# GpSimd's statements behind the image softmax, SyncE's transfers in a new order: a cross-attention kernel on one core

**Profiler page.** One profiled execution on the slowest core, in us unless ns is written; L12 is line 12 of the kernel. 1 busy time (PEld: TensorE's weight loads), 2 busy tenths in 40 slices (PEclk: granted clock), 3 DMA queues, 4 the chain that ended last, 5 costly groups with the idle time before them and its releaser, 6 DMA issues.

```text
span 211.7 us, 6123 instructions
## 1 busy us (share of the span) xinstructions
PE 200.3 (95%) x1541; PEld 185.6 (88%) x1541; DVE 182.2 (86%) x1139; ACT 171.8 (81%) x563; POOL 159.6 (75%) x268
## 2 busy tenths in 40 slices
PE   8897999999899999999999999999999999997984
PEld 8776989989799998999899998899898989896972
DVE  4646788899988999899999999898998899989793
ACT  2639989899789888989789888989888898987721
POOL 6138516449897998969896989879798969898770
PEclk9999999999999999999999999999999999999999
DMA  5746357859688876989697868788786958550101
GB/s 139 172 142 155 76 156 151 233 102 261 144 244 212 218 200 141 255 214 257 139 263 183 230 178 206 207 195 228 149 240 146 265 131 241 111 163 2 46 5 46
DMA packets 48557, 36.25 MB, mean 171 GB/s; under 512 B 7857, under 2 KB 42250, under 8 KB 48522
## 3 DMA queue, kind: packets, MB, share of 16 engines
q1 hardware_dynamic: 47882, 35.43, 65.9%
q10 hardware_dynamic: 640, 0.43, 0.8%
HBM read 14.75 MB, written 5.37 MB: 95 GB/s over the span
## 4 chain that ended last, share of the span: by engine, by line
POOL 40%; PE 29%; issue 11%; ACT 11%; DVE 6%; POOLq 0%; ACTq 0%; DVEq 0%
POOL rnorm L625 15%; POOL ip_prod L374 6%; PE probsT_ps L1170 4%; ACT probs L789 4%; POOL ip_half L379 4%; PE main_ps L1188 4%; PE main_ps L1190 4%; PE pa L1067 4%; PE score_ps L1216 3%; ACT probsT L737 2%; PE main_ps L1072 2%; PE pb L1258 2%; POOL text L575 2%; PE pb L1159 2%; DVE junk L912 2%
## 5 line engine op out<-in xcount | busy, mean ns | idle before, releaser
L789 ACT ACTIVATE probs<-score_ps,negmax 128x124 f32<-128x124 f32 x320 | 90.1, 375 | 2.6 <-DVE negmax L963 2.5
L912 DVE CUSTOM_DVE_ANT_0 junk<-main_ps,probs 128x124 f32<-128x124 f32 x320 | 78.2, 281 | 7.6 <-PE main_ps L1190 5.8
L1188 PE MATMUL main_ps<-main_rhs,probsT 124*128 124x137 f32 x320 | 65.9, 287 | 0.8 <-DVE small L914 0.6
L1190 PE MATMUL main_ps<-main_rhs,probsT 124*128 124x137 f32 x320 | 63.3, 279 | 0.0
L737 ACT ACTIVATE probsT<-probsT_ps 124x512 f32<-124x512 f32 x80 | 48.3, 603 | 12.4 <-PE probsT_ps L1170 12.0
L625 POOL TENSOR_TENSOR rnorm<-clamped,exponent 128x20 f32<-128x20 f32 x15 | 53.2, 3545 | 1.5 <-DVE clamped L897 1.5
L963 DVE TENSOR_REDUCE negmax<-score_ps 128x4 f32<-128x496 f32 x80 | 53.1, 664 | 0.0
L1188 PEld LDWEIGHTS main_ps<-main_rhs,probsT 124*128 124x128 f32 x320 | 48.6, 190 | 3.4 <-issue 2.0
L1190 PEld LDWEIGHTS main_ps<-main_rhs,probsT 124*128 124x128 f32 x320 | 48.8, 188 | 0.0
L1170 PE MATMUL probsT_ps<-ident_sb,probs 128*124 128x128 f32 x320 | 47.9, 272 | 0.0
L1170 PEld LDWEIGHTS probsT_ps<-ident_sb,probs 128*124 128x124 f32 x320 | 39.5, 138 | 6.5
(11 more groups left out here) (177 smaller groups left out, 298.3 us busy)
## 6 DMA issues: line engine op xcount, KB each, us to landing
main_rhs<-g_stage SPq DMA_DIRECT2D x16, 660.0 KB, 4.4
k_diag<-k_stack SPq DMA_DIRECT2D x60, 80.0 KB, 2.6
vrep<-vip_d SPq DMA_DIRECT2D x13, 320.0 KB, 4.2
q_d<-qT_split SPq DMA_DIRECT2D x12, 320.0 KB, 4.9
q_stack<-q_d SPq DMA_DIRECT2D x12, 320.0 KB, 3.7
ctxT_sb<-ctxT SPq DMA_DIRECT2D x16, 124.0 KB, 3.9
xq_sb<-xq SPq DMA_DIRECT2D x6, 256.0 KB, 4.5
xn_sb<-xn SPq DMA_DIRECT2D x15, 80.0 KB, 3.5
```

Of the source, the lines that this page charges most:

```text
L789: last = act.activation(probs[p][:, h, :], score_ps[(p * G + g) % 2][:, j * TOK:j * TOK + T], ACT.Exp, bias=negmax[p][:, h:h + 1])
L912: dve.tensor_tensor_reduce(junk[:, 2 * r + a, :], u, probs[wb][:, h, :], 1.0, 0.0, ALU.mult, ALU.add, norm2[wb][:, h:h + 1])
L1188: pe.matmul(main_ps[r][:, 0:MAIN], probsT[mp][:, 2 * r, :], blk[:, RW - MAIN:RW], start=True, stop=True)
L1190: pe.matmul(main_ps[r][:, MAIN:2 * MAIN], probsT[mp][:, 2 * r + 1, :], blk[:, 0:MAIN], start=True, stop=True).then_inc(s_main, 1)
```

**Timings so far.**

| what | value |
|---|---|
| time, median of 3 runs (range) | 213.9 us (213.51 to 215.6) |
| profiled execution: time, span | 213.54 us, 211.7 us |
| busy: PE, PEld, DVE, ACT, POOL | 95%, 88%, 86%, 81%, 75% |
| granted TensorE clock over the span | 1.0 of full speed |
| DMA: moved, queue 1's share of 16 engines | 36.25 MB, 65.9% |
| chain that ended last: POOL, PE, issue, ACT, DVE | 40%, 29%, 11%, 11%, 6% |

**Task.**

```python
q = heads(x @ W_q); k_t = heads(text @ W_k); v_t = heads(text @ W_v)
probs_t = softmax(q k_t^T * Dh**-0.5)
text_out = probs_t v_t
attn_scores = q k_ip^T * Dh**-0.5
qsem = l2norm(probs_t @ text)             # per head, 128 x 256
sem  = qsem @ l2norm(ip)^T                # 128 x 4 per head
probs_ip = softmax(attn_scores + 0.5 * sem) * spatial_mask
out = (text_out + probs_ip v_ip) @ W_out + b_out + x
```

**Change tried.** GpSimd: `ip_stage` and the context columns, which stood ahead of `centred`, and the residue of the inputs (`xq_residue`, windows 1, 3, 5, 7 and 9), which stood between `centred` and the image sums, now all stand behind the image sums `ip_exp_half` and `ipsum`. SyncE: the load of `q_stack` goes first in the window; the loads of `xq` and `vrep` go ahead of that of `xn`; the output store is issued one window later, ahead of the spreading of `g_stage`, where it waited at the window's end for that window's `out_sb`. The last of these stores moves behind the windows.

```diff
--- before.py
+++ after.py
@@ -422,7 +422,13 @@
 
             def window(b, p, i, w):
                 n = 1 - p
-                if has(w) and has(w, ahead=2):
+                if has(w, ahead=1) and w + 1 >= OLD:
+
+                    wait(sp, s_q_store[n], 16 * (i + p - 1))
+                    wait(sp, s_scores, G * b)
+                    sp.dma_start(q_stack[n][:, :, :].bitcast(F32),
+                                 q_d[b + 1].rearrange("g r s -> r g s")).then_inc(s_q_load[n], 16)
+                if has(w, ahead=2):
 
                     wait(sp, s_ctx_mm, b + 1)
                     wait(sp, s_v_mm, b - 1)
@@ -432,26 +438,19 @@
                 if w + 2 < OLD:
                     wait(sp, s_q_mm, b + 1)
                     sp.dma_start(xT_sb[p][:, :, :], xT[b + 2]).then_inc(s_xT_in[p], 16)
-                if has(w, ahead=1) and w + 1 >= OLD:
-
-                    wait(sp, s_q_store[n], 16 * (i + p - 1))
-                    wait(sp, s_scores, G * b)
-                    sp.dma_start(q_stack[n][:, :, :].bitcast(F32),
-                                 q_d[b + 1].rearrange("g r s -> r g s")).then_inc(s_q_load[n], 16)
+                if w % 2 == 0 and (w + 6) // 2 < B // 2:
+                    x_load((w + 6) // 2)
                 if has(w, lag=2):
-
-                    wait(sp, s_final, b - 3)
-                    sp.dma_start(xn_sb[p][:, :], xn[b - 2]).then_inc(s_xn_in[p], 16)
 
                     if w == 2:
                         sp.wait_ge(s_vip_out, 16)
-                    if w is None or w - 2 < LAST:
+                    if w - 2 < LAST:
                         wait(sp, s_ipout, 3 * (b - 4) + 1)
                         sp.dma_start(vrep[p][:, :, :, :].rearrange("s m h d -> s (m h d)"),
                                      bass.AP(vip_d.tensor, vip_d.offset + (b - 2) * (NIP * C),
                                              [[0, S], [1, NIP * C]])).then_inc(s_vrep_in[p], 16)
-                if w % 2 == 0 and (w + 6) // 2 < B // 2:
-                    x_load((w + 6) // 2)
+                    wait(sp, s_final, b - 3)
+                    sp.dma_start(xn_sb[p][:, :], xn[b - 2]).then_inc(s_xn_in[p], 16)
                 if has(w, ahead=1):
 
                     wait(sp, s_scores, G * b)
@@ -471,6 +470,12 @@
                         wait(sp, s_kT, b + 2)
                         sp.dma_start(k_split[T:TOK, :, :, :, :].rearrange("t h d a x -> t (h d a x)").bitcast(F32),
                                      kip_d[bass.ds((b + 2) * NIP, NIP), :]).then_inc(s_kip_in, 16)
+                if has(w, lag=4):
+
+                    wait(sp, s_final, b - 3)
+                    sp.dma_start(out[b - 4], out_sb[p][:, :]).then_inc(s_store[p], 16)
+                if has(w, ahead=1):
+
                     wait(sp, s_main, NPAIR * b)
                     wait(sp, s_gstage, b + 2)
                     sp.dma_start(main_rhs[n][:, :, D + 1:D + 1 + NIP + TOK],
@@ -480,15 +485,12 @@
                         sp.dma_start(vip_d, vip_sb[:, :]).then_inc(s_vip_out, 16)
                 if w != 0 and w + 3 < B:
                     q_store((w + 3) // 2 if w % 2 == 1 else (w + 2) // 2, 1 - w % 2)
-                if has(w, lag=3):
-
-                    wait(sp, s_final, b - 2)
-                    sp.dma_start(out[b - 3], out_sb[n][:, :]).then_inc(s_store[n], 16)
 
             windows(sp, window)
             sp.dma_start(tail_xn[:, :], xn[B - 1]).then_inc(s_tail_xn_in, 16)
             sp.wait_ge(s_final, LAST)
             sp.dma_start(xn_sb[0][:, :], xn[B - 2]).then_inc(s_xn_in[0], 16)
+            sp.dma_start(out[LAST - 1], out_sb[0][:, :]).then_inc(s_store[0], 16)
             sp.wait_ge(s_final, LAST + 1)
             sp.dma_start(out[LAST], out_sb[1][:, :]).then_inc(s_store[1], 16)
             sp.wait_ge(s_final, LAST + 2)
@@ -579,6 +581,17 @@
                     wait(pool, s_vst, b)
                     wait(pool, s_main, NPAIR * (b - 1))
                     v_columns(p)
+                if has(w, lag=2):
+
+                    wait(pool, s_ipmax, b - 1)
+                    pool.tensor_tensor(centred[:, :, :], fused[:, :, :],
+                                       ipmax[:, :].unsqueeze(2).broadcast_to([S, H, NIP]), ALU.subtract).then_inc(s_centred, 1)
+                if has(w, lag=2):
+
+                    wait(pool, s_ipexp, b - 1)
+                    pool.tensor_tensor(ip_exp_half[:, :, :], ip_exp[:, :, 0:2], ip_exp[:, :, 2:4], ALU.add).then_inc(s_ipsum, 1)
+                    wait(pool, s_ipsum, 2 * (b - 2) + 1)
+                    pool.tensor_tensor(ipsum[:, :], ip_exp_half[:, :, 0], ip_exp_half[:, :, 1], ALU.add).then_inc(s_ipsum, 1)
                 if has(w, lag=1):
 
                     wait(pool, s_max, G * b)
@@ -590,19 +603,8 @@
                     wait(pool, s_v_mm, b - 1)
                     pool.tensor_copy(ctxT_sb[p][:, :, T:TOK],
                                      ipunitT[:, :, bass.ds((b + 2) * NIP, NIP)]).then_inc(s_ipcol, 1)
-                if has(w, lag=2):
-
-                    wait(pool, s_ipmax, b - 1)
-                    pool.tensor_tensor(centred[:, :, :], fused[:, :, :],
-                                       ipmax[:, :].unsqueeze(2).broadcast_to([S, H, NIP]), ALU.subtract).then_inc(s_centred, 1)
                 for m in splits(w):
                     xq_residue(m)
-                if has(w, lag=2):
-
-                    wait(pool, s_ipexp, b - 1)
-                    pool.tensor_tensor(ip_exp_half[:, :, :], ip_exp[:, :, 0:2], ip_exp[:, :, 2:4], ALU.add).then_inc(s_ipsum, 1)
-                    wait(pool, s_ipsum, 2 * (b - 2) + 1)
-                    pool.tensor_tensor(ipsum[:, :], ip_exp_half[:, :, 0], ip_exp_half[:, :, 1], ALU.add).then_inc(s_ipsum, 1)
                 if w + 2 < OLD:
 
                     wait(pool, s_vst, b + 1)
```

**Effect.** Run time went down by 1.4%.

The kernel after takes 211.32 us (median, 210.69 to 213.3), the kernel before 214.07 us beside it; the ratio is 0.9864, with a 95% interval of 0.9837 to 0.9891. Of the 16 executions after, three took 212.94 to 213.3 us at a mean granted clock of 0.990 to 0.992, and of the 16 before four took 215.52 to 215.77 us, so that a ratio of few executions depends on how many of these it holds. The profiled span after is 209.3 us, 2.4 us shorter than before.

A forecast was written before the change was run, and what follows sets the result against it. The chain of waits, mostly through GpSimd and centred, was taken to bound the windows; eight windows at 0.4 us give 3.2 us, less some for the residue's windows, about 2.8 us: 211.1 us, range 208.5 to 214.4.

The forecast's parts named there:

- The work ahead of `centred` is on the path: GpSimd, windows: what stands ahead of centred delays ScalarE's group 2 and all behind it; ScalarE idles 5.8 us in 8 windows.
- 0.41 us a window: GpSimd: ip_stage and context columns, 0.28 + 0.13 us, move into its 1.16 us wait for the reciprocal; loop closes about 0.4 us sooner.
- The windows with the residue gain little, the next ones get it: Windows 3, 5, 7, 9: the 0.69 us residue fills the short reciprocal wait, little gain; ScalarE's earlier start helps the next window.
- the deduction in the sum: Eight windows at 0.4 us give 3.2 us, less some for the residue's windows: about 2.8 us.
- GpSimd stays the limit in the windows with the residue: Windows 3, 5, 7, 9: with the 0.69 us residue behind the sums, GpSimd itself still limits, so these windows gain little.
- another bound too, 11.17 us: ScalarE and TensorE alone, one exponential to the next, against 11.5 us a window: no window gains much beyond its centred wait.
- SyncE's order counts for nothing: SyncE waited 18.4 us for the output to be stored, but no compute engine's wait for a load was read: nothing counted.
- The way to slower: GpSimd idles until the exponential; moved 0.41 us and residue's 0.69 us delay rnorm about 0.3 us nearly every window: 217 us; slower by over 1%: 0.09.

**Why the prediction was right, and which steps of it were not.**

The prediction said 211.1 us; 211.32 us was measured, a ratio of 0.9864 (0.9837 to 0.9891). The main cause is that `centred`, the input of ScalarE's image exponential `ip_exp`, comes earlier on GpSimd. ScalarE had been idle for it in windows 3, 5, 7 and 9 and in most of the last ones, 5.8 us in all, and with it everything behind it on ScalarE and TensorE was late. With `ip_stage` and the context columns behind it, that idle time fell to 3.3 us, and windows 3 to 15 from 148.90 to 146.23 us. (A window is counted here from `rip_masked`, GpSimd's first step behind VectorE's reciprocal, to the next `rip_masked`; the residue is `xq_residue`, which GpSimd makes in windows 1, 3, 5, 7 and 9.)

- *The work ahead of `centred` is on the path: right.* With `centred` alone moved ahead, and the image sums left at the end, windows 3 to 15 took 146.38 us. With only the residue moved they took 148.82 us, no gain. The timed ratio of the first was 0.9942 (0.9897 to 0.9987), a smaller gain than the trace's windows show; two of its six executions, at 213.23 and 214.22 us against 211.79 to 212.20 us of the others, draw it up, and what made these two longer was not traced.
- *0.41 us a window: right in size, in part by luck.* The prediction added up `ip_stage` and the context columns as they stood in window 8, 0.28 + 0.13 us. In the traces before and after, ScalarE's idle time ahead of `ip_exp` in windows 5, 7 and 9 went from 0.73 to 0.31 us, by 0.42. But in these windows the two statements had taken more, 0.55 us in window 9 from the start of `ip_stage` to that of `centred`, and `centred` itself took 0.46 us after the change where it had taken 0.32: from the first start to the end of `centred` it was 0.87 us before and 0.46 us after. The two differences, which the prediction did not have, cancelled each other; the last section says what they go with. This is ScalarE's timeline, window 9, before and then after:

```profile
125.49 0.27 ACT L783 ACTIVATE ip_exp<-centred 128x80 f32<-128x80 f32 x1 [0.73 <-POOL centred L596]
```

```profile
124.00 0.27 ACT L785 ACTIVATE ip_exp<-centred 128x80 f32<-128x80 f32 x1 [0.31 <-POOL centred L587]
```

- *The windows with the residue gain little, the next ones get it: right; the deduction in the sum stood in the wrong place.* Windows 3, 5, 7 and 9 gained 0.00 to 0.03 us, windows 4, 6, 8 and 10 gained 0.39 to 0.44 us. Windows 12 to 15 gained 0.13 to 0.31 us. The sum, 2.67 us, is close to the 2.8 us of the prediction (eight windows at 0.4 us, less some for those with the residue). But of the eight windows in which ScalarE had waited, those with the residue, 3, 5, 7 and 9, gave 0.42 us of its idle time each, and window 11 gave 0.47; what was missing was in windows 12, 14 and 15, which have no residue and gave 0.11, 0.30 and 0.01 us. That the sum came so near is luck in part.
- *GpSimd stays the limit in the windows with the residue: wrong as the reason.* When the residue was moved once more, from behind the image sums into GpSimd's wait for the exponential, the windows with the residue fell from 11.5 to 11.28 us on GpSimd, the ones between rose from 11.27 to 11.47 us, and two windows together still took 22.75 us (22.78 with the change); the ratio was again 0.9864. So GpSimd's full windows were not what capped the gain. After the change the stream of TensorE runs without a gap in the middle windows (69.3 to 115.1 us): 45.80 us busy of 45.80, where it was 45.13 before. The chain that ended last of the kernel after, from 60 to 130 us, is TensorE's alone:

```profile
by line: PE main_ps L1190 21.6%; PE main_ps L1192 20.5%; PE probsT_ps L1172 19.3%; PE pa L1069 14.0%; PE score_ps L1218 10.3%; PE pb L1260 5.5%; PE pb L1161 5.1%; PE pa L1147 2.0%; PE pb L1246 1.9%
```

  No run made TensorE's stream shorter, so that it is the next limit rests on these rows. The prediction had another bound too, 11.17 us for ScalarE and TensorE from one exponential to the next, against 11.5 us a window. Before the change these distances were 12.07 and 11.17 us by turns, 23.24 us for two windows; two of 11.17 us would have left 0.9 us, and the two windows became shorter by 0.46 us.
- *SyncE's order counts for nothing: right.* Alone it gave 213.81 us against 213.73 us, ratio 1.0007 (0.9981 to 1.0032), though it took away some 9 us of SyncE's waiting for the output. GpSimd's order alone gave 211.69 us against the same 213.73 us, ratio 0.9899 (0.9853 to 0.9946). Whether the two together give a few tenths of a microsecond more than GpSimd's alone stays open; the intervals overlap.
- *The way to slower, which did not come,* was that the moved work would hold back `rnorm`, the power at the end of GpSimd's window, in nearly every window. GpSimd's wait for the exponential did grow, from 7.4 to 9.2 us, and its wait for the reciprocal shrank from 11.1 to 6.3 us: the moved work fitted into the latter.

For a reader of the busy shares: the Trainium skill, "Perfetto Trace Analysis", section "Identifying the Most-Contended Engine", warns that TensorE's matmul busy share is no good measure of how near it is to its peak, and names the busy share of the weight loads among the better ones. Here that share went from 42.57 to 43.45 us of 45.80, 93% to 95%, in the middle windows, so both rows point the same way. That GpSimd is not the cap was told by the residue's move, which freed GpSimd and changed nothing.

**What to carry to other kernels.**

In an engine's program, put the statement that another engine stands idle for first, and work that nobody waits for into the engine's own waits for replies. What such a move can give depends on the other engine's idle time and on the gaps that are left in the next engine's stream. Here, in every two of the middle windows, ScalarE was idle for 0.73 us and TensorE for about 0.33 us; the move of 0.41 us made the two windows 0.46 us shorter and left TensorE without a gap, and a second move, which freed GpSimd further, was worth nothing. A queue's long waits need not cost anything: when about half of SyncE's 18.4 us of waiting for the output was taken away, the time stayed as it was.

**What the runs showed of the hardware that was not expected.**

A GpSimd instruction on 128x80 elements took about 0.13 us longer when VectorE's `attn_out`, which adds two tiles in SBUF, had begun just ahead of it. Before the change that was `ip_stage` in windows 5, 7 and 9, 0.45 us, and `centred` took 0.32; after, it is `centred`, 0.45 to 0.46 us, and `ip_stage` takes 0.32. So `centred` ended only 0.41 us sooner in window 9, where the two instructions taken from ahead of it had taken 0.55 us. VectorE's timeline, window 9, before and then after:

```profile
124.55 0.32 DVE L987 TENSOR_TENSOR attn_out<-ip_out,text 128x160 f32<-128x160 f32 x1
```

```profile
123.46 0.32 DVE L989 TENSOR_TENSOR attn_out<-ip_out,text 128x160 f32<-128x160 f32 x1
```

It begins 0.04 to 0.05 us before GpSimd's instruction in both. It goes with `attn_out` and not with the residue: in window 3, which has the residue, neither instruction had `attn_out` beside it and both took 0.32 us, and in window 12, which has none, `ip_stage` took 0.44 us before the change, begun 0.05 us behind `attn_out`. The seven traces hold `centred` and `ip_stage` 203 times. Without `attn_out` beside them (145 times) they took 0.31 to 0.33 us; with `attn_out` begun 0.04 to 0.16 us ahead of them (27 times) 0.40 to 0.46 us; and with `attn_out` begun behind them (31 times) 0.31 to 0.33 us. In the ten of these where it began within 0.13 us it was `attn_out` that took longer, 0.38 to 0.43 us. So of the two it was the later one that was held up. The kernel with `centred` alone moved ahead shows both in window 8, GpSimd and then VectorE:

```profile
112.59 0.32 POOL L585 TENSOR_TENSOR centred<-fused,ipmax 128x80 f32<-128x80 f32 x1
112.87 0.40 POOL L591 TENSOR_TENSOR ip_stage<-ip_score,one 128x80 f32<-128x80 f32 x1
```

```profile
112.71 0.39 DVE L987 TENSOR_TENSOR attn_out<-ip_out,text 128x160 f32<-128x160 f32 x1
```

No run took `attn_out` away; that it is the cause rests on these cases, in which its place beside GpSimd's instructions differs and the longer times with it. The Trainium skill, "GPSIMD Engine Reference", section "Specifications", says that GpSimd shares its interfaces to SBUF with VectorE and contends with VectorE's instructions that have two inputs in SBUF; the traces agree with that, with about 0.13 us in window 9.
